# Weight preparation moved behind the first score maxima, identity products ahead of the centring, and a new plan of places

**Profile.** The page is one execution under the profiler, slowest core; times in us unless marked ns, Lnnn a source line. Parts: engine busy times, 40 slices in busy tenths (PEclk is TensorE's granted clock), DMA queues, the critical chain, the costliest instruction groups (busy, mean ns, idle before and its releaser), DMA issues.

```text
span 705.5 us, 8604 instructions; the slowest of 8 cores (701.6 to 705.5 us)
## 1 busy us (share of the span) xinstructions
PE 546.0 (77%) x2843; PEld 247.2 (35%) x2843; DVE 549.8 (78%) x1131; ACT 374.9 (53%) x668; POOL 156.8 (22%) x205
## 2 busy tenths in 40 slices
PE   4278976888978897888978967296358999998655
PEld 2123313234323532322524644184214332322325
DVE  4988799776877788786567967998798877773696
ACT  3214756457773576847686443441314677677411
POOL 2720045010041000301014731465310220000011
PEclk9558978999998999999998999599667999999979
DMA  4540001300024000500006000700230023000001
GB/s 92 133 110 1 3 0 62 96 2 1 1 64 93 1 2 1 143 17 0 2 19 223 0 1 2 238 2 4 87 67 2 1 68 91 2 2 0 1 0 31
DMA packets 22892, 29.39 MB, mean 42 GB/s; under 512 B 5280, under 2 KB 19616, under 8 KB 22336
## 3 DMA queue, kind: packets, MB, share of 16 engines
q1 hardware_dynamic: 22848, 28.84, 15.3%
HBM read 18.61 MB, written 10.03 MB: 41 GB/s over the span
## 4 chain that ended last, share of the span: by engine, by line
PE 41%; DVE 40%; issue 9%; ACT 8%; POOL 1%; DMA 1%; SPq 0%; ACTq 0%; DVEq 0%
DVE nm L733 12%; PE ps L474 10%; PE ps L432 8%; PE ps_core L451 8%; DVE ps L1018 3%; ACT work L571 3%; PE ps L392 2%; DVE work L1024 2%; PE ps L803 2%; PE ps L786 2%; DVE work L1086 1%; DVE work L212 1%; DVE work L1095 1%; PE ps L795 1%; PE ps L462 1%
## 5 line engine op out<-in xcount | busy, mean ns | idle before, releaser
L733 DVE TENSOR_REDUCE nm<-ps 128x1 f32<-128x512 f32 x384 | 248.7, 683 | 72.0 <-PE ps L432 70.8
L571 ACT ACTIVATE work<-ps_core 128x512 f32<-128x512 f32 x384 | 217.2, 596 | 99.1 <-PE ps_core L451 97.5
L432 PE MATMUL ps<-K,Q 112*128 112x512 bf16 x384 | 155.5, 413 | 39.7 <-DVE nm L733 36.5
L451 PE MATMUL ps_core<-Q,K 114*128 114x512 bf16 x384 | 148.3, 394 | 18.1 <-ACT work L571 14.7
L474 PE MATMUL ps<-work,vx 128*16 128x512 f32 x768 | 104.3, 615 | 2.9 <-ACT work L571 2.7
L202 POOL TENSOR_SCALAR ln_var<-ln_mv 128x4 f32<-128x4 f32 x22 | 4.3, 194 | 358.0 <-DVE ln_mv L194 316.6
L432 PEld LDWEIGHTS ps<-K,Q 112*128 112x128 bf16 x384 | 37.7, 100 | 131.5 <-DVE nm L733 112.9
L451 PEld LDWEIGHTS ps_core<-Q,K 114*128 114x128 bf16 x384 | 36.6, 98 | 111.2 <-ACT work L571 80.1
L1024 DVE TENSOR_TENSOR_SCAN work<-work,ps 128x512 f32<-128x512 f32 x32 | 39.0, 1219 | 1.0
L552 ACT ACTIVATE maxT<-ps 8x512 bf16<-8x512 bf16 x24 | 14.0, 585 | 38.9 <-PE ps L438 38.9
L987 POOL TENSOR_TENSOR work<-work 128x512 f32<-128x512 f32 x20 | 25.5, 1274 | 22.2 <-DVE work L1024 22.2
(11 more groups left out here) (226 smaller groups left out, 852.6 us busy)
## 6 DMA issues: line engine op xcount, KB each, us to landing
parts<-work SPq DMA_DIRECT2D x12, 384.0 KB, 3.4
work<-c_rows SPq DMA_DIRECT2D x2, 2048.0 KB, 12.3
parts<-work SPq DMA_DIRECT2D x12, 256.0 KB, 2.3
s_csx<-c_rows SPq DMA_DIRECT2D x2, 1536.0 KB, 15.7
Q<-parts SPq DMA_DIRECT2D x12, 192.0 KB, 4.5
K<-parts SPq DMA_DIRECT2D x12, 192.0 KB, 5.3
parts<-work SPq DMA_DIRECT2D x12, 128.0 KB, 1.8
Q<-maxT SPq DMA_DIRECT2D x96, 2.0 KB
```

What stands on the lines that cost most here:

```text
L432: pe.matmul(k.bank(f % 2), k.Q[h // HP][0:PRODUCTS, h % HP, t * P:(t + 1) * P], k.K[0:PRODUCTS, h % HP, :], start=True, stop=True).then_in ...
L451: pe.matmul(k.core_bank(n % CORE_BANKS), k.K[0:ROWS, h % HP, kt * P:(kt + 1) * P], k.Q[h // HP][0:ROWS, h % HP, :], start=True, stop=True) ...
L571: act.activation(k.pr[:, u % PROBS, :], k.core_bank(u % CORE_BANKS), ACT.Exp, scale=SOFTMAX_SCALE)\
L733: dve.tensor_reduce(k.nm[:, t, g, place:place + 1], k.bank(max_bank("scores", n)), AX_X, ALU.max)\
```

**Old kernel.**

| what (core 0, the slowest) | value |
|---|---|
| median of 3 runs | 709.16 us |
| the profiled execution | 707.43 us, span 705.5 us, mean granted TensorE clock 0.896 |
| busy over the span | PE 546.0 us, DVE 549.8 us, ACT 374.9 us, POOL 156.8 us |
| 0 to 38.6 us | first maximum at 38.64 us |
| 38.6 to 60 us | PE 16.36, DVE 18.20 of 21.40 us, granted clock 0.56 |
| 60 to 90 us | PE 28.03, DVE 24.15 of 30 us, granted clock 1.00 |
| 120 to 200 us | PE 69.81, DVE 63.01 of 80 us, granted clock 0.98 |
| first statistics of batch 1 | 77.59 us |
| chain that ended last, by engine | PE 41%, DVE 40%, idle issue 9%, ACT 8% |

**Reference program.**

```
x = x + attn_a(layernorm(x))            # 16 heads of 8 channels, rms norm and rotary on q, k
    scores = q @ k.T / sqrt(8); softmax over keys; @ v; @ wo.T
x = x + ffn(layernorm(x))               # ternary
    gamma = mean(abs(W)) + 1e-6
    Wq = sign(W / gamma) * minimum(round(abs(W / gamma)), 1)      # W_fc and W_proj
    h = layernorm(gelu(x @ Wq_fc.T)) * ln_w + ln_b;  h @ Wq_proj.T
x = x + attn_b(layernorm(x)); x = x + ffn(layernorm(x)); x = x + scan(layernorm(x))
x = x + fp4(layernorm(x)); x = x + attn_c(layernorm(x)); x = x + fp4(layernorm(x))
    # fp4: inputs and weights are put on the E2M1 grid in blocks of 16, scaled by their largest
```

**Modification.**

- The loads for the ternary weights and for the first layer's output weights are issued later; the centring product of the first layer waits for its own weights alone, no longer for the rotary tables' loads.
- Ten products of the identity with itself (six, then four) are put on PE ahead of the centring.
- The centring of the second and third attention's weights and the whole ternary preparation get planned places from C_SETUP = 38 on; before they stood at 14 to 35.
- The three grid passes over the FP4 weights move from the planned places 65.6, 66.2 and 115.4 to 56.0, 98.6 and 103.8.
- Transposes and copies in an attention's preparation on PE and ACT get a shift of their own in each attention layer (LATE_0, LATE_1). Two hunks in `attention_act` that only add `+ k.late[l]` to a yield are left out below.
- PACE, SPARE and SKEW get new numbers.

```diff
@@ -392,13 +392,13 @@
         pe.matmul(k.bank((t + 1) % BANKS)[:, 0:3 * C], k.xnT[:, t * P:(t + 1) * P], a.wqkv[:, :], start=True,
                   stop=True).then_inc(k.proj_full.sem, 1)
     for s in range(2):
-        yield (A_QT, A_KT)[s]
+        yield (A_QT, A_KT)[s] + k.late[l]
         pe.wait_ge(k.qk_ready[s].sem, k.qk_ready[s].at(l, 1))
         for t in range(NT):
             last = pe.transpose(k.bank(1 + s)[:, t * P:(t + 1) * P], k.qkp[:, t, s, :], k.ident[:, :])
         last.then_inc(k.qkT_full.sem, 1)
     for pair in range(FIRST_PAIRS):
-        yield A_FIRST_TURN[pair]
+        yield A_FIRST_TURN[pair] + k.late[l]
         if pair:
             pe.wait_ge(k.res_ready.sem, k.res_ready.at(l, 2))
         for s in range(2):
...
@@ -498,6 +498,7 @@
     last.then_inc(k.turned.sem, 1)
     yield outputs_at(3) + 2.8
     pe.wait_ge(k.turned_out.sem, k.turned_out.at(TURNS[a.ln], 2 + GROUPS))
+    pe.wait_ge(a.loaded, a.loads)
     for t in range(NT):
         last = pe.matmul(k.bank(1)[:, t * P:(t + 1) * P], k.aoT[:, t * P:(t + 1) * P],
                          a.wo[:, :], start=True, stop=True)
...
@@ -1109,6 +1110,12 @@
     return (2 * t + 1) % BANKS, (2 * t + 2) % BANKS
 
 
+def keep_warm(pe, k, n):
+
+    for _ in range(n):
+        pe.matmul(k.core_bank(0)[:, 0:P], k.ident[:, :], k.ident[:, :], start=True, stop=True)
+
+
 def fp4_pe(pe, k, l, q):
     yield Q_TURN
     pe.wait_ge(k.xq_ready.sem, k.xq_ready.at(l, 1))
...
@@ -1224,7 +1231,7 @@
 
 
 
-W_GRID, W_STEP = (65.6, 66.2, 115.4), 0.5
+W_GRID, W_STEP = (56.0, 98.6, 103.8), 0.5
 W_TURN = F_RES - 0.9
 W_OUT = F_RES - 0.4
 
...
@@ -1285,8 +1292,7 @@
     yield 0.0
     sp.dma_start(k.batch[0].x[:, :, :], w["x"][0].rearrange("(t p) c -> p t c", p=P)).then_inc(k.batch[0].x_loaded, 16)
     for a in k.attn:
-        sp.dma_start(a.wqkv[:, :], a.w_qkv).then_inc(a.loaded, 16)
-        sp.dma_start(a.wo[:, :], a.w_out).then_inc(a.loaded, 16)
+        sp.dma_start(a.wqkv[:, :], a.w_qkv).then_inc(a.wqkv_loaded, 16)
         for i, g in enumerate(a.gain):
             sp.dma_start(a.small[:, i, 0:g.shape[0]], g.rearrange("(a d) -> a d", a=1).broadcast_to((P, g.shape[0])))\
                 .then_inc(a.loaded, 16)
...
@@ -1301,16 +1307,14 @@
             sp.dma_start(a.bqkv[:, :], a.b_qkv.rearrange("(a d) -> a d", a=1).broadcast_to((P, 3 * C)))\
                 .then_inc(a.loaded, 16)
             sp.dma_start(a.bo[:, :], a.b_out.rearrange("(a d) -> a d", a=1).broadcast_to((P, C))).then_inc(a.loaded, 16)
-        if a.rope:
-            yield 1.0
-            f = k.ffn
-            sp.dma_start(f.raw[:, 0, :], w["f_wfc"]).then_inc(f.loaded, 16)
-            sp.dma_start(f.raw[:, 1, :].rearrange("p (c d) -> p c d", c=FC),
-                         w["f_wproj"].rearrange("(c p) d -> p c d", p=P)).then_inc(f.loaded, 16)
-            sp.dma_start(f.lnw[:, :], w["f_lnw"]).then_inc(f.loaded, 16)
-            sp.dma_start(f.lnb[:, :], w["f_lnb"]).then_inc(f.loaded, 16)
-            yield 2.0
+        sp.dma_start(a.wo[:, :], a.w_out).then_inc(a.loaded, 16)
     yield 3.0
+    f = k.ffn
+    sp.dma_start(f.raw[:, 0, :], w["f_wfc"]).then_inc(f.loaded, 16)
+    sp.dma_start(f.raw[:, 1, :].rearrange("p (c d) -> p c d", c=FC),
+                 w["f_wproj"].rearrange("(c p) d -> p c d", p=P)).then_inc(f.loaded, 16)
+    sp.dma_start(f.lnw[:, :], w["f_lnw"]).then_inc(f.loaded, 16)
+    sp.dma_start(f.lnb[:, :], w["f_lnb"]).then_inc(f.loaded, 16)
     sp.dma_start(k.batch[1].x[:, :, :], w["x"][1].rearrange("(t p) c -> p t c", p=P)).then_inc(k.batch[1].x_loaded, 16)
     q = k.fp4
     for i, m in enumerate((w["q_gate"], w["q_up"])):
...
@@ -1396,6 +1400,9 @@
     act.activation(s.A[:, :], s.A[:, :], ACT.Copy, scale=-1.0).then_inc(s.ready, 1)
 
 
+C_SETUP = 38.0
+
+
 def centred_act(act, k):
     for n, a in enumerate(k.attn):
         yield C_AT[n] + 0.8
...
@@ -1411,8 +1418,8 @@
     act.activation(f.bias[:, :], bank(0)[:, 0:C], ACT.Copy).then_inc(f.ready, 1)
 
 
-C_AT = (1.4, 20.0, 21.0)
-C_SUM, C_FFN = 24.0, 33.0
+C_AT = (1.4, C_SETUP + 2.4, C_SETUP + 3.2)
+C_SUM, C_FFN = C_SETUP + 4.0, C_SETUP + 8.0
 C_FC, C_MEAN, C_BIAS = 5, 6, 7
 
 
...
@@ -1422,11 +1429,16 @@
 
 def setup_pe(pe, k):
     f, bank, steps = k.ffn, k.batch[1].bank, k.pe_setup
+    yield 0.0
+    pe.wait_ge(k.pool_setup.sem, IDENT_SET)
+    keep_warm(pe, k.batch[0], 6)
+    yield 1.2
+    keep_warm(pe, k.batch[0], 4)
     for n, a in enumerate(k.attn):
         yield C_AT[n]
         if n == 0:
             pe.wait_ge(k.dve_setup.sem, CENTRING_SET)
-        pe.wait_ge(a.loaded, a.loads)
+        pe.wait_ge(a.wqkv_loaded, a.wqkv_loads)
         steps.done(pe.matmul(centred_bank(k, n)[:, 0:3 * C], k.centring[:, :], a.wqkv[:, :], start=True, stop=True))
     yield C_SUM
     pe.wait_ge(k.dve_setup.sem, F_SUMMED)
...
@@ -1467,28 +1479,28 @@
     yield 8.0
     around_products(dve, k.batch[0], steps)
     assert steps.n == QK0_SET
-    yield 14.0
+    yield C_SETUP
     dve.wait_ge(f.loaded, f.loads)
     for i in range(2):
         steps.done(dve.scalar_tensor_tensor(out=f.wabs[:, i, :], in0=f.raw[:, i, :], scalar=-1.0, in1=f.raw[:, i, :],
                                             op0=ALU.mult, op1=ALU.max))
-    yield 18.0
+    yield C_SETUP + 1.0
     dve.wait_ge(steps.sem, steps.n)
     steps.done(dve.tensor_reduce(f.wsum[:, :], f.wabs, AX_X, ALU.add))
     assert steps.n == F_SUMMED
-    yield 26.0
+    yield C_SETUP + 4.6
     dve.wait_ge(k.pe_setup.sem, 1 + len(k.attn))
     steps.done(dve.tensor_scalar(f.wsum[:, :], k.batch[1].bank(0)[:, 0:2], 1.0 / (FF * C), 1e-6, ALU.mult, ALU.add))
-    yield 27.0
+    yield C_SETUP + 4.9
     dve.wait_ge(steps.sem, steps.n)
     steps.done(dve.reciprocal(f.wrec[:, :], f.wsum[:, :]))
-    yield 28.0
+    yield C_SETUP + 5.2
     dve.wait_ge(steps.sem, steps.n)
     for i in range(2):
         dve.tensor_scalar(f.wabs[:, i, :], f.raw[:, i, :], f.wrec[:, i:i + 1], 0.5, ALU.mult, ALU.is_gt)
         last = dve.tensor_scalar(f.wneg[:, i, :], f.raw[:, i, :], f.wrec[:, i:i + 1], -0.5, ALU.mult, ALU.is_lt)
     steps.done(last)
-    yield 30.0
+    yield C_SETUP + 6.8
     dve.wait_ge(steps.sem, steps.n)
     dve.tensor_tensor(f.weights[:, 0, :], f.wabs[:, 0, :], f.wneg[:, 0, :], ALU.subtract)
     steps.done(dve.tensor_tensor(f.signs, f.wabs[:, 1, :], f.wneg[:, 1, :], ALU.subtract))
...
@@ -1515,13 +1527,15 @@
 
 
 EARLY = 0.3
-PACE_EARLY_0 = (1.000, 0.963, 1.000, 1.008, 1.000, 0.984, 1.135, 1.019)
-PACE_EARLY_1 = (1.000, 0.974, 1.001, 0.919, 1.085, 1.246, 1.003, 0.825)
-PACE_LATE_0 = (1.000, 1.000, 1.000, 1.031, 1.082, 1.041, 1.000, 1.132)
-PACE_LATE_1 = (1.000, 1.065, 1.000, 1.027, 0.982, 1.039, 0.999, 0.847)
-SPARE_0 = (2.9, 3.4, 3.1, 1.9, -0.7, 1.5, 28.6, -0.7)
-SPARE_1 = (-1.5, 6.8, 2.9, 1.3, -2.9, 1.9, -3.2, 21.7)
-SKEW = 50.5
+PACE_EARLY_0 = (1.000, 0.596, 1.000, 1.008, 1.000, 0.984, 1.135, 1.019)
+PACE_EARLY_1 = (0.900, 0.974, 1.168, 0.899, 1.085, 1.309, 1.006, 0.825)
+PACE_LATE_0 = (1.025, 0.997, 1.000, 1.020, 1.083, 1.041, 1.000, 1.142)
+PACE_LATE_1 = (1.046, 1.065, 1.000, 1.245, 0.982, 1.039, 0.999, 0.869)
+SPARE_0 = (6.1, 1.7, -3.7, 7.4, 1.5, -0.7, 28.6, -3.0)
+SPARE_1 = (-3.2, 5.6, 0.7, -3.2, -2.9, 1.3, -3.3, 9.9)
+LATE_0 = (-1.0, 1.7, 0.1)
+LATE_1 = (0.5, 0.2, 0.0)
+SKEW = 53.2
 FINISH = 1e6
 
 
...
@@ -1537,6 +1551,7 @@
     k.ident, k.identb, k.half = consts.ident, consts.identb, consts.half
     k.pool_setup, k.dve_setup, k.act_setup = consts.pool_setup, consts.dve_setup, consts.act_setup
     k.bank_free = F_SUMMED + 1 if b else None
+    k.late = (LATE_0, LATE_1)[b]
     k.x = sb("x", [P, NT, C])
     k.work = sb("work", [P, WORK, S])
     k.ps = ctx.enter_context(nc.psum_tensor(f"ps{b}", [P, BANKS, S], F32))
...
@@ -1699,7 +1714,9 @@
             if a.biased:
                 a.b_qkv, a.b_out = w[f"{tag}_bqkv"], w[f"{tag}_bo"]
                 a.bqkv, a.bo = sb(f"{tag}_bqkv", [P, 3 * C]), sb(f"{tag}_bo", [P, C])
-            a.loads = 16 * (2 + len(a.gain) + (4 if a.rope else 0) + (2 if a.biased else 0))
+            a.wqkv_loaded = nc.alloc_semaphore(f"{tag}_wqkv_loaded") if a.rope else a.loaded
+            a.loads = 16 * (2 + len(a.gain) + (3 if a.rope else 0) + (2 if a.biased else 0))
+            a.wqkv_loads = 16 if a.rope else a.loads
             return a
 
 
```

More of the change, by code:

```diff
@@ L521, in attention_act @@
     for s in range(2):
-        yield A_PARTS + 0.8 * s
+        yield A_PARTS + 0.8 * s + k.late[l]
         act.wait_ge(k.qkT_full.sem, k.qkT_full.at(l, s + 1))
@@ L526, in first_out @@
     def first_out(pair):
-        yield A_FIRST_OUT[pair]
+        yield A_FIRST_OUT[pair] + k.late[l]
         if l == 0 and pair == 0:
@@ L534, in first_out @@
                 .then_inc(k.first_out.sem, 1)
-            yield A_FIRST_OUT[pair] + 0.5 * (e + 1)
+            yield A_FIRST_OUT[pair] + 0.5 * (e + 1) + k.late[l]
         act.activation(k.K[0:PRODUCTS, pair, :], first_bank(k, pair, 1)[0:PRODUCTS, :], ACT.Copy)\
@@ L539, in attention_act @@
```

(2 more changed lines are left out.)

**After the run.** Change in run time: -0.99%.

The kernel takes 702.11 us against 708.9 us before; the ratio is 0.9901, 95% interval 0.9887 to 0.9915, so 6.0 to 8.0 us less. In some executions one die runs slower (731.13 and 724.02 us among the five of the new kernel); every ratio leaves these out, the medians in microseconds do not, so gains are compared by the ratios. The profiled execution took 700.69 us.

The account below looks back on a forecast made before the run. Two places were taken to bind: batch 0's serial head, and batch 1's head, where DVE carries both batches. The sum was 709.2 - 2 - 4, about 703.2 us, range 696.5 to 708.8 us.

Parts of the forecast that it names:

- the head's term: Serial head of batch 0: first maximum near 33 instead of 38.64 us; of 5.6 us about 2 us stay.
- the larger term: Head of batch 1, DVE full from 90 to 120 us: moving grid passes frees about 8 us, 4 us kept.
- the half that is lost: Of about 8 us leaving DVE, only 4 us count as kept, since PE and DVE both load 120 to 200 us.
- The start of the first centring: Batch 0's head: with its own semaphore the centring product starts near 6.7 instead of 9.33 us, 2.6 us earlier.
- The rest of the way to the first maximum: Batch 0's head: taking the 1.20 us sum and two centring products out of the way gives about 3 us more.
- Identity products, worth nothing at the end: Identity products on PE were to fall into idle PE time; no gain was counted for them.
- Paces, worth nothing: The new paces were given nothing; the larger SKEW was said to cost order, not work.

Follow-up runs that it names:

- new head alone: Changed kernel with paces, spares, batch distance, preparation shifts and grid-pass places as before; own centring wait, identity products, displaced ternary work and centrings stay: 707.73 us, ratio 0.9967.

**Why the prediction held, and where its steps missed.**

The prediction was 703.2 us, as the kernel before less 2 us for the head and 4 us for the grid passes; measured were 702.11 us against 708.9 us. The time held, and so did the larger term; the head's term has the right size without its way being shown.

**The main cause** is the place of the FP4 weights' grid passes. In the kernel before, two of three stood in the preparation of batch 1's first attention, where DVE was busy 28.70 of 30 us. Moving the three passes, one line and nothing else, took the kernel before from 708.79 to 704.02 us (ratio 0.9937, 0.9913 to 0.9962); putting them back in the changed kernel took it from 702.11 to 707.97 us (ratio to the kernel before 0.9972 instead of 0.9901). At least part of the loss went through PE, whose order is fixed: it stood idle ahead of batch 1's transposes of q and k, with batch 0's score products behind them, for 3.4 to 4.6 us in every core of the kernel before and for at most 1.2 us with the passes moved and nothing else.

- **Grid passes, 4 us of about 8 us kept: right in size.** By the ratios the three comparisons gave 3.8 us (added to the new head), 4.5 us (alone) and 5.0 us (put back), each give or take about 1.5 us. The prediction named DVE as the engine that limits this stretch; the traces show PE waiting as well, as said above, and that wait of one batch behind the other's work was not in the prediction. It laid the half that is lost to the load on PE and DVE from 120 to 200 us. That fits: with the passes alone moved, batch 0's last exponential (near 130 us) came 6.0 us earlier and the first exponential of its second attention (near 237 us) 3.9 us; with the new head in both kernels these were 6.2 and 4.5 us. What takes the rest in between was not looked at.
- **The prediction missed one cost of the first pass**: it pushed a DVE step of two small subtractions into POOL's select, where they took 2.11 us instead of 0.49 us. What that is worth in the kernel's time stays open, as putting the passes back in the changed kernel cost 5.0 us with these subtractions at 0.28 us. The Trainium skill, page "SBUF — State Buffer", section "Who interferes with whom", says that a DVE instruction with two SBUF inputs contends with a GpSimd instruction that reads SBUF, and that whoever comes first holds the port to its end; the trace agrees, since the subtractions read two SBUF tiles each, the select reads one, and the pair of them, begun at 113.05 us, ended at 115.16 us, just behind the select (113.08 to 115.08 us): the second one waited for it.
- **Head, 2 of 5.6 us kept: right in size, in part by luck.** With the new head alone the kernel took 707.73 us, by the ratio 2.3 us less (1.0 us either way). The prediction took the ternary work that now stands among the maxima, 3.55 us, off the lead and kept the rest. The traces show another way: the lead was 6.4 us at the first maximum, 8.6 us at the 16th and 0.3 us at the 48th, since the displaced ternary steps and centring products stopped DVE and PE in turn (DVE waited 1.44 and 1.76 us for score products behind setup products). So nearly all of the lead was gone there, and in the profiled executions the spans of the median cores differ by 0.4 us (704.0 and 703.6 us). By which way the timed 2.3 us were kept stays open.
- **Two terms of the head were mis-sized, and they offset each other.** The start of the first centring was to come 2.6 us earlier; in the median core it moved from 8.25 to 7.09 us, 1.2 us. The 9.33 us came from one core whose loads were late, and the four identity products stood in front; without these it was 5.91 us. The rest of the way to the first maximum was to give about 3 us and gave 5.2 us, so that 6.4 us stand against 5.6 us.
- **Identity products, worth nothing at the end: right; "fall into idle PE time": wrong.** The first centring product took 488 ns after, 980 ns before and 1009 ns with them taken out (median), so they put it at the faster of the clock's two levels, 2.4 GHz instead of 1.2 GHz. The granted clock of the trace can't show it, as it reads 1.00 from 5 to 10 us in both kernels. They were not idle time filled for nothing either: with them ahead, the centring started 1.2 us later. The first maximum gained 1.0 us by them, the kernel nothing that can be told (ratio 0.9901 with and 0.9896 without them). The Trainium skill, page "TensorE: Matmul & The Clock Gate", section "Part 1: The HAM clock gate (the "warmup" mystery)", says that the array is at 1.2 GHz by default and that activity releases it to 2.4 GHz; the ratio of two between those durations agrees.
- **Paces, worth nothing: not refuted.** From the new head and grid places with the old paces, distance and shifts (703.58 us, ratio 0.9914, 0.9898 to 0.9931) to the full change (ratio 0.9901, 0.9887 to 0.9915) lie 0.9 us by the ratios, give or take 1.5 us. These numbers were only changed all together. They moved batch 0's 64th maximum from 101.3 to 99.1 us, but beside the old grid places they brought nothing (707.97 us with and 707.73 us without them): PE then stood idle 6.2 to 6.9 us ahead of batch 1's transposes, against 4.1 to 4.6 us.

**What to carry to other kernels.**

Look for preparation that is wanted much later and stands by its planned place in the one stretch where its engine has no idle time; one changed line moves it and shows what it costs. Look for its price on the other engines too: here it was idle time of PE, whose fixed order held one batch back behind the other's late preparation. Don't count a lead at an early point as a gain: follow it through later points of the same chain (here the 16th and the 48th maximum), since work that was merely put behind that point takes it back. Take the size of a gain from several executions, and not from the two that were profiled: for one step here these gave 6.0 us in the median core, and all executions together 3.6 us.

**What the runs showed of the hardware.**

- A DVE step of two subtractions over 128x64 took 2.11 us beside a select of 2.00 us on POOL and 0.49 us just ahead of one. The pair of 128x512 steps that form the ternary magnitudes (each a multiplication and a maximum) took 2.35 us beside a product on POOL and 1.28 us with POOL idle.
- Ten identity products (four-byte floats, 128x128), from 1.91 us on, halved the duration of the centring product behind them (1009 ns without them, 488 ns with them). The windows' clock column reads 1.00 from 5 to 10 us in the kernel before as well, where the product took 980 ns: that early in the span, read the clock from durations.
- Cores with the same program ended 6.1 us apart in one execution (702.6 and 696.5 us), the later one with 0.890 as mean granted clock against 0.902.
